# A lattice layer with 20 chunks through turned products and 12 through broadcast probabilities, and 35 fewer products of constants a pass

## The chip, the core and the metric

One Trainium2 chip, one core of it. The kernel is one program that is launched once. The metric is the device time in microseconds (us) of that launch. Engines: TensorE (PE in the profile, its weight loads PEld), VectorE (DVE), ScalarE (ACT), GpSimd (POOL), and SyncE (SP), which issues DMAs here. Each engine runs its own instructions in order; semaphores order them between engines.

## What is computed

The reference is a tower of four layers over 8 sequences of 256 tokens with 64 features, in float32:

```python
h = _L0_tok_ref(x, ...)                  # table of 64 tokens through two expert layers
h = h + _L0_attn_ref(_layernorm(h), ...) # 8 heads, sparse mask from edges
h = h + _L0_ffn_ref(_layernorm(h), ...)  # the lattice, below
h = h + _L1_attn_ref(_layernorm(h), ...) # 16 query heads, band of 128
h = h + _L1_ffn_ref(_layernorm(h), ...)  # 32 experts, the best one
h = h + _L2_attn_ref(_layernorm(h), ...) # causal, compressed q and kv
h = h + _L2_ffn_ref(_layernorm(h), ...)  # 8 experts with a capacity
h = h + _L3_attn_ref(_layernorm(h), ...)
h = h + _L3_ffn_ref(_layernorm(h), ...)  # attention of 4 heads, then 8 experts, the best two
```

The change works on the lattice, `_L0_ffn_ref`. For each token the 6 best of 64 experts are taken, and the token's features go through the 64x64 matrix of each, weighted by its probability:

```python
logits = jnp.einsum('bsd,ed->bse', x, gate_w)
top_logits, indices = jax.lax.top_k(logits, 6)
scores = jax.nn.softmax(top_logits, axis=-1)
W_sel = lattice_weights[indices]                       # 64 x 64 each
xW = jnp.einsum('bsd,bskde->bske', x, W_sel)
lattice_out = jnp.einsum('bske,bsk->bse', xW, scores)
```

followed by a projection, a residual and a layer norm.

## The kernel before

Four passes (`for i in range(PASSES)`) of two sequences each. The two sequences of a pass are the chains c = 0 and 1; each has two tiles t of 128 tokens. The stages of a pass are serial, since the residual h goes through all of them; the two chains overlap within a stage. Every order and every semaphore count is written by hand; the counts that one pass adds to a semaphore stand in A_PASS (L53), and `due(s, n)` adds those of the passes before.

The lattice is a sum over all 64 experts with probabilities that are zero but for six. The 64 matrices are 32 chunks of 128 rows (two experts each), held in SBUF as `lat` (from the piece "lattice"). The sum grows in one PSUM bank, `lat_sum` (L805), 64 outputs on either half of the partitions times 512 tokens. The chunks go one of two ways; LT = 4 (L52) says that the first 4 x 4 = 16 are turned and the other 16 are spread.

- Turned: in step x (tile t = x % 2, eight experts k8 = x // 2) VectorE multiplies the tokens' features by eight probabilities, one product of 128x512 a chain (L1755, into `zb`). TensorE turns it in four transposes a chain (L446 is the line of all transposes, L442 of all other matmuls), ScalarE copies the turned product into `zT` (L1212), and TensorE multiplies it by the chunks, four products a chain, in the iteration after (y = x - 1). VectorE's product x waits for the transposes of x - 2, TensorE's transposes of x wait for the copies of x - 2.
- Spread: the probabilities are turned (prob, 64 experts x 512 tokens), copied by ScalarE into p_rows (L1206), stored to DRAM by SyncE (L370, `prob_by_expert`), and read back in four groups g of four chunks. A group is two DMAs of 512 KB (L375), one for each half of the partitions: all 64 partitions of a half get the same four rows of 2 KB, those of the experts of one parity. They land in att and qT, buffers of the attentions. VectorE multiplies a group by the features of all tokens, `x_twice`, in two instructions of 128x1024 (L1746, spread_scaled), and TensorE multiplies it by its four chunks, 512 columns each (lattice_spread, L807).

VectorE's order is: products of steps 0 to 3; then, from x = 4 on, product x and the scaling of group x - 4 behind it. So the product of x = 5 is queued behind the scaling of group 0. TensorE's order in iteration x: the transposes of x, the products of y = x - 1, and for y = 4 to 6 the group y - 4; group 3 comes after the loop. ScalarE then copies `lat_sum` out (L1215).

`hold(j, n)` (L513) issues n products of the identity with itself into a PSUM region that nobody reads. They stand ahead of waits, where TensorE would be idle otherwise. `features` (L517) transposes normalized rows, `project` (L527) multiplies the result, copied by ScalarE (L1125, L1201), by a weight; it begins with hold(0, 2).

```python
if x >= 4:
    spread_scaled(x - 4)          # VectorE, L1757
...
if 4 <= y < 7:
    lattice_spread(y - 4)         # TensorE, L845
```

## Time and profile before

| | |
|---|---|
| median of 3 runs | 1218.47 us (1216.89 to 1220.55) |
| the profiled execution | 1222.37 us, its span 1220.5 us |
| PE busy in the span | 1106.5 us (91%) |
| DVE / ACT / POOL busy | 766.6 / 511.9 / 152.6 us |
| mean granted clock of TensorE | 0.985 of 2.4 GHz |

The span is the time from the first to the last instruction of the program. PE's 91% contains the products of constants and is no measure of useful work. The page's chain of work is followed back from the last instruction; the order of time and the windows show one stage at a time. A releaser in brackets, as [6.39 <-DMA ...], tells how long the engine was idle before the row and what ended that.

### The profile page before, as it was taken

What the parts mean: (1) busy time and instruction counts of PE and PEld (TensorE: products, weight loads), DVE (VectorE), ACT (ScalarE), POOL (GpSimd) and SP (SyncE); (2) the same over time, 40 slices, a digit from 0 to 9 for tenths busy, and PEclk for the clock granted to TensorE, in tenths of its full rate; (3) what the DMA queues carried; (4) which work ended last, traced back from release to release, by engine and by line L of the source; (5) the groups of instructions that cost most, each with busy time, mean ns of one, the idle gap of its engine ahead of it and who ended that gap; (6) DMA issues with size and microseconds to landing.
All of it is one profiled execution on the core that took longest, in us unless ns stands there. A gap on an engine that the chain in (4) does not pass through costs nothing.

```text
span 1220.5 us, 21299 instructions
## 1 busy us (share of the span) xinstructions
PE 1106.5 (91%) x8273; PEld 806.7 (66%) x8273; DVE 766.6 (63%) x2870; ACT 511.9 (42%) x1378; POOL 152.6 (12%) x152
## 2 busy tenths in 40 slices
PE   5898999999899899999899899999889899989988
PEld 4666675777558566676667676576756766667665
DVE  6866678446665678554565668744565657944565
ACT  5813288212533159421442328721253216932144
POOL 1010250001001051000001034000100107000010
PEclk8999999999999899999999999999999999999999
DMA  8006000000002400000000700000000330000000
GB/s 214 2 1 140 4 2 2 1 1 1 1 6 48 97 1 2 1 1 1 1 1 6 143 1 1 1 1 1 1 1 5 70 74 1 1 2 1 1 1 6
DMA packets 13505, 25.70 MB, mean 21 GB/s; under 512 B 3602, under 2 KB 4435, under 8 KB 13148
## 3 DMA queue, kind: packets, MB, share of 16 engines
q1 hardware_dynamic: 13404, 24.34, 9.2%
q8 instruction: 65, 1.06, 0.4%
q14 instruction: 36, 0.29, 0.1%
HBM read 23.29 MB, written 1.05 MB: 20 GB/s over the span
## 4 chain that ended last, share of the span: by engine, by line
PE 55%; DVE 25%; DMA 6%; POOL 6%; ACT 6%; issue 2%; SPq 1%; POOLq 0%; DVEq 0%
PE ps L442 43%; PE ps L446 12%; POOL rstd L407 5%; DMA qT<-prob_by_expert 4%; DVE att L1979 2%; DVE parts L1482 2%; ACT pr L1171 1%; DVE qT L1979 1%; ACT pT L1106 1%; DVE pr L1599 1%; DVE xc L1891 1%; POOL exs L414 1%; DMA vecs<-in_vecs 1%; SPq L375 1%; DVE mv L1486 1%
## 5 line engine op out<-in xcount | busy, mean ns | idle before, releaser
L442 PE MATMUL ps<-pack_early 128*128 128x128 f32 x2232 | 291.0, 280 | 0.2
L442 PEld LDWEIGHTS ps<-pack_early 128*128 128x128 f32 x2232 | 267.9, 193 | 16.3 <-issue 14.2
L407 POOL TENSOR_TENSOR rstd<-st,half 128x2 f32<-128x2 f32 x96 | 68.7, 729 | 965.9 <-DVE st L1489 846.1
L1145 ACT ACTIVATE pr<-ps,nb,exs 128x128 f32<-128x128 f32 (+1 forms) x256 | 127.1, 513 | 8.9 <-DVE nb L1589 8.9
L446 PE MATMUL ps<-pack_early,pr 128*128 128x128 f32 x536 | 79.1, 282 | 15.7 <-DVE pr L1599 7.7
L446 PEld LDWEIGHTS ps<-pack_early,pr 128*128 128x128 f32 x536 | 57.0, 141 | 43.0 <-DVE pr L1599 15.8
L1125 ACT ACTIVATE xT<-ps 64x256 f32<-64x256 f32 (+1 forms) x56 | 21.1, 379 | 145.0 <-PE ps L446 145.0
L1586 DVE TENSOR_REDUCE mx<-ps 128x2 f32<-128x256 f32 (+1 forms) x128 | 65.4, 553 | 20.6 <-POOL exs L414 11.6
L1599 DVE TENSOR_SCALAR pr<-pr,rr 128x128 f32<-128x128 f32 (+1 forms) x256 | 64.5, 316 | 2.3
L1212 ACT ACTIVATE zT<-ps 128x512 f32<-128x512 f32 x64 | 35.3, 598 | 67.0 <-PE ps L446 67.0
L442 PE MATMUL ps<-pack_late,xT 128*128 128x64 f32 (+4 forms) x288 | 59.3, 342 | 3.7 <-DVE sm L1785 3.7
L442 PE MATMUL ps<-kT,qT 64*128 64x128 f32 (+1 forms) x512 | 59.3, 350 | 0.0
L1136 ACT ACTIVATE prT<-ps 128x768 f32<-128x768 f32 x64 | 52.0, 812 | 14.5 <-PE ps L446 9.0
L446 PE MATMUL ps<-pack_early,zb 128*128 128x128 f32 x256 | 38.3, 298 | 19.6 <-DVE zb L1755 19.5
L442 PE MATMUL ps<-prT,vv 128*64 128x256 f32 (+1 forms) x512 | 55.5, 338 | 0.0
L414 POOL TENSOR_TENSOR exs<-qsum,half 128x4 f32<-128x4 f32 (+1 forms) x32 | 52.2, 1652 | 20.3 <-DVE qsum L1792 14.6
L1145 ACT ACTIVATION_READ_ACCUMULATOR pr<-ps,nb,exs 128x1 f32 x256 | 53.1, 207 | 0.0
L442 PEld LDWEIGHTS ps<-pack_late,xT 128*128 128x128 f32 (+1 forms) x288 | 38.3, 190 | 20.7 <-issue 12.6
L1171 ACT ACTIVATE pr<-ps,nb 128x128 f32<-128x128 f32 (+1 forms) x96 | 39.9, 432 | 26.3 <-DVE nb L1635 18.7
L446 PEld LDWEIGHTS ps<-pack_early,zb 128*128 128x128 f32 x256 | 30.3, 151 | 30.6 <-DVE zb L1755 29.0
L442 PE MATMUL ps<-pT,pack_late 128*64 128x256 f32 (+1 forms) x256 | 50.4, 389 | 0.0
L442 PEld LDWEIGHTS ps<-kT,qT 64*128 64x128 f32 x512 | 33.5, 186 | 20.3 <-issue 20.3
(337 smaller groups left out, 1999.4 us busy)
## 6 DMA issues: line engine op xcount, KB each, us to landing
att<-prob_by_expert SPq DMA_DIRECT2D x16, 512.0 KB, 8.5
qT<-prob_by_expert SPq DMA_DIRECT2D x16, 512.0 KB, 15.4
pack_late<-in_late SPq DMA_DIRECT2D x1, 2752.0 KB
pack_early<-in_early SPq DMA_DIRECT2D x1, 704.5 KB, 7.4
w<-in_late SPq DMA_DIRECT2D x2, 340.0 KB
pack_early<-in_early SPq DMA_DIRECT2D x1, 544.0 KB
att<-in_ids SPq DMA_DIRECT2D x1, 512.0 KB
prob_by_expert<-prT SPq DMA_DIRECT2D x4, 128.0 KB, 2.2
```

The lines of the kernel that those rows point to most:

```text
L407: nc.gpsimd.tensor_tensor(rstd[c][:, 0:2], st[c][:, 2, 0:2], half[:, 0:1].to_broadcast([P, 2]), ALU.pow).then_inc(rstd_ready, 1)
L414: nc.gpsimd.tensor_tensor(exs[c][:, t, lo:hi], qsum[c][:, t, lo:hi], half[:, 0:1].to_broadcast([P, hi - lo]), ALU.pow).then_inc(scales_rea ...
L442: return nc.tensor.matmul(o, l, r, start=start, stop=stop, **k)
L446: return nc.tensor.transpose(o, i, ident[0:k, 0:k])
L1136: a(prT[c][:], ps[:, 4 * c + 2:4 * c + 4, :].rearrange("p a b -> p (a b)")[:, 0:6 * P], ACT.Copy).then_inc(at_probsT, 1)
L1145: last = a(pr[c][:, 3 * P * e + at:3 * P * e + at + wd], bank(c, e)[:, at:at + wd], ACT.Exp, bias=nb[c][:, 2 * t + e:2 * t + e + 1], scale ...
L1171: last = a(pr[c][:, x:x + wd], bank(c, e)[:, at:at + wd], ACT.Exp, bias=nb[c][:, 2 * t + e:2 * t + e + 1], scale=scale(s, c, e, t), accum_ ...
L1212: a(zT[x % 2][c][:], bank(c, x % 2), ACT.Copy).then_inc(zT_ready, 1)
L1482: last[c] = done(v.bn_stats(parts[c][:, t, :], src[c][:, t, :]))
L1586: last[c] = done(v.tensor_reduce(mx[c][:, 2 * t:2 * t + 2], ps[:, 4 * c:4 * c + 2, at:at + wd], AX.X, ALU.max))
L1599: q = v.tensor_scalar(x, x, rr[c][:, 2 * t + e:2 * t + e + 1], None, ALU.mult)
L1979: q = v.scalar_tensor_tensor(hid[t][c][:, x * HIDDEN3:(x + 1) * HIDDEN3], bank(c, b)[:, HIDDEN3:2 * HIDDEN3], prob[c][:, t, x:x + 1], th[c ...
```

## The change

The lattice is split anew, 20 chunks turned (LT = 5, ten steps x) and 12 spread (three groups in att[0], att[1] and qT[0]). So that a group's rows lie next to each other in DRAM, VectorE writes the normalized probabilities in the order of parity, then pair, into `sel` (four instructions of 64 columns in place of two of 128 in `prob`); a DMA of the spread then reads one row of 8 KB for all 64 partitions in place of four of 2 KB. The products of the turned way read their probabilities from the new order. VectorE scales group g behind the product x = 7 + g; TensorE takes group 0 after y = 6, group 1 after y = 8, group 2 after the loop. Everywhere in the pass the number of products of constants is set anew: `project` has none unless told so, most others are shortened, and the features of L2_attn_in have two more (11).

```diff
-LT = 4
+LT = 5
...
-        spread = [b[:].rearrange("p a q -> p (a q)").rearrange("p (b n) -> p b n", b=4) for b in att + qT]
+        spread = [b[:].rearrange("p a q -> p (a q)").rearrange("p (b n) -> p b n", b=4) for b in att + qT[0:1]]
...
-            by_parity = p_dram.rearrange("(b a) n -> a b n", a=2)
...
-                for g in range(4):
+                for g in range(8 - LT):
                     for half_ in range(2):
-                        src = by_parity[half_:half_ + 1, 4 * LT + 4 * g:4 * LT + 4 * g + 4, :].to_broadcast([D, 4, 2 * T])
-                        sp.dma_start(spread[g][D * half_:D * half_ + D, :, :], src).then_inc(spread_ready[g], 16)
+                        at = 32 * half_ + 4 * LT + 4 * g
+                        src = p_dram[at:at + 4, :].rearrange("b n -> (b n)").unsqueeze(0).to_broadcast([D, 8 * T])
+                        sp.dma_start(spread[g][D * half_:D * half_ + D, :, :].rearrange("p b n -> p (b n)"),
+                                     src).then_inc(spread_ready[g], 16)
...
-            def project(n, lhs, weight, at=2, ready=feat_ready):
+            def project(n, lhs, weight, busy=0):
 
                 width = weight.shape[1]
-                hold(0, 2)
-                for c in CH:
-                    pe.wait_ge(ready, due(ready, nth(n, c)))
-                    for t in TILES:
-                        last = mm(bank(c, at)[:, t * width:(t + 1) * width], lhs[c][0:weight.shape[0], t * P:(t + 1) * P], weight)
+                hold(0, busy)
+                for c in CH:
+                    pe.wait_ge(feat_ready, due(feat_ready, nth(n, c)))
+                    for t in TILES:
+                        last = mm(bank(c, 2)[:, t * width:(t + 1) * width], lhs[c][0:weight.shape[0], t * P:(t + 1) * P], weight)
                     last.then_inc(proj_ready, 1)
...
-                        hold(c, 3)
+                        hold(c, 3 - c)
...
-                hold(0, 2)
...
-                            hold(2, 4)
+                            hold(2, 2)
...
-                    hold(3, 3)
+                    hold(3, 1 + c)
...
-                                  spread[g][:, q, :], start=False, stop=(g == 3 and q >= 2))
+                                  spread[g][:, q, :], start=False, stop=(g == 2 and q >= 2))
...
-                        last = turn(bank(1, 2)[0:D, (2 * c + t) * P:(2 * c + t + 1) * P], prob[c][:, t, :])
+                        last = turn(bank(1, 2)[0:D, (2 * c + t) * P:(2 * c + t + 1) * P], sel[c][:, t, :])
...
-                        if 4 <= y < 7:
-                            lattice_spread(y - 4)
-                lattice_spread(3).then_inc(lattice_all, 1)
-                hold(0, 3)
+                        if y in (6, 8):
+                            lattice_spread(y // 2 - 3)
+                lattice_spread(2).then_inc(lattice_all, 1)
+                hold(0, 2)
...
-                features("L1_attn_in", xn, busy=22)
+                features("L1_attn_in", xn, busy=20)
                 n = TURN["L1_attn_in"]
-                project(n, xT, wide("L1_wkv"))
+                project(n, xT, wide("L1_wkv"), busy=1)
...
-                        hold(3, 6 if t else 8)
+                        hold(3, 5 if t else 8)
...
-                hold(3, 4)
...
-                hold(2, 3)
...
-                hold(2, 3)
...
-                features("L2_attn_in", xn, busy=9)
-                hold(2, 2)
...
-                hold(2, 5)
+                hold(2, 3)
...
-                project(TURN["L3_moe_in"], xT2, w("L3_router"))
+                project(TURN["L3_moe_in"], xT2, w("L3_router"), busy=2)
...
-                            hold(3, 0 if c else 3)
+                            hold(3, 0 if c else 1)
...
-                    v.tensor_tensor(prob[c][:], prob[c][:], bcast(rr[c][:, 0:2], D), ALU.mult).then_inc(p_ready, 1)
+                    for t in TILES:
+                        q = v.tensor_scalar(sel[c][:, t, :].rearrange("p (a b) -> p b a", a=2),
+                                            prob[c][:, t, :].rearrange("p (b a) -> p b a", a=2), rr[c][:, t:t + 1], None, ALU.mult)
+                    q.then_inc(p_ready, 1)
...
-                        v.tensor_tensor(zb[x % 2][c][:], bcast_heads(xd[c][:, t, 0, :], 8),
-                                        bcast(prob[c][:, t, 8 * k8:8 * k8 + 8], D), ALU.mult).then_inc(z_ready, 1)
-                    if x >= 4:
-                        spread_scaled(x - 4)
+                        by_expert = sel[c][:, t, :].rearrange("p (a b) -> p b a", a=2)[:, 4 * k8:4 * k8 + 4, :]
+                        v.tensor_tensor(zb[x % 2][c][:].rearrange("p (b a) d -> p b a d", a=2),
+                                        xd[c][:, t, 0:1, :].unsqueeze(1).to_broadcast([P, 4, 2, D]),
+                                        by_expert.unsqueeze(3).to_broadcast([P, 4, 2, D]), ALU.mult).then_inc(z_ready, 1)
+                    if x >= 7:
+                        spread_scaled(x - 7)
```

What is left out of the diff: A_PASS and the semaphores' names follow the three groups; the wait of TensorE on `scaled` and the loop bounds are as before. The loop over c in `project` is only written again.

## Rows read from the trace of the kernel before

**Rows 1.** The page: the span, and the chain that ended last, by engine.
```profile
span 1220.5 us, 21299 instructions
...
PE 55%; DVE 25%; DMA 6%; POOL 6%; ACT 6%; issue 2%; SPq 1%; POOLq 0%; DVEq 0%
```

**Rows 2.** The page, DMA issues: out<-in, queue, operation, count, KB each, us to landing.
```profile
att<-prob_by_expert SPq DMA_DIRECT2D x16, 512.0 KB, 8.5
qT<-prob_by_expert SPq DMA_DIRECT2D x16, 512.0 KB, 15.4
...
att<-in_ids SPq DMA_DIRECT2D x1, 512.0 KB
```

**Rows 3.** Instructions that touch prob_by_expert: ns min/median/max, first and last start; who waited.
```profile
L370 SPq DMA_DIRECT2D prob_by_expert<-prT x4: 471/476/476, 99.4 to 963.7; - x4
...
  DVE att L1746: 28.8, 8
  DVE qT L1746: 7.5, 8
```

**Rows 4.** Line 1215, the lattice's sum copied out, same columns as rows 3.
```profile
L1215 ACT ACTIVATE pT<-ps x8: 378/380/383, 129.7 to 993.9; 128x256 f32<-128x256 f32 x8
```

**Rows 5.** Order of time, pass 2, lattice: start us, us, engine, line, count [idle before].
```profile
385.35 0.48 DVE L1739 TENSOR_TENSOR prob<-prob,rr 128x128 f32<-128x128 f32 x2
...
387.06 0.47 SPq L370 DMA_DIRECT2D prob_by_expert<-prT  x1
387.13 1.95 PE L446 MATMUL ps<-pack_early,zb 128*128 128x128 f32 x16
...
392.08 1.09 PE L446 MATMUL ps<-pack_early,zb 128*128 128x128 f32 x8
...
398.42 2.36 DVE L1746 TENSOR_TENSOR att<-att,pr 128x1024 f32<-128x1024 f32 x2 [6.39 <-DMA att<-prob_by_expert]
400.69 1.29 DVE L1755 TENSOR_TENSOR zb<-xd,prob 128x512 f32<-128x512 f32 x2
...
401.43 1.97 PE L446 MATMUL ps<-pack_early,zb 128*128 128x128 f32 x8 [5.19 <-DVE zb L1755]
...
403.23 2.36 DVE L1746 TENSOR_TENSOR att<-att,pr 128x1024 f32<-128x1024 f32 x2 [1.25 <-DMA att<-prob_by_expert]
...
408.05 2.36 DVE L1746 TENSOR_TENSOR qT<-qT,pr 128x1024 f32<-128x1024 f32 x2 [1.25 <-DMA qT<-prob_by_expert]
...
413.18 1.89 PE L442 MATMUL ps<-qT,pack_late 128*64 128x512 f32 x8
...
417.70 0.66 ACT L1215 ACTIVATE pT<-ps 128x256 f32<-128x256 f32 x2 [4.74 <-PE ps L442]
```

**Rows 6.** Windows: busy us (count) by engine, granted clock, DMA share, GB/s.
```profile
394.00:410.00 16.00, 10.81 (x90) 7.71 (x88) 9.09 (x10) 3.37 (x6) 0.00 (x0) 0.79 1.05 213
7.00:10.00 3.00, 0.11 (x1) 0.11 (x2) 2.86 (x15) 2.99 (x8) 0.00 (x0) 1.00 0.99 185
20.00:26.00 6.00, 5.12 (x32) 3.67 (x30) 2.58 (x12) 2.85 (x8) 0.00 (x0) 0.73 0.96 379
```

**Rows 7.** Windows, same columns as rows 6: L2's counts, pass 2 and pass 1.
```profile
542.00:545.40 3.40, 3.40 (x27) 3.19 (x26) 2.55 (x27) 0.34 (x3) 0.00 (x0) 0.50 0.00 0
...
253.90:256.60 2.70, 2.69 (x31) 2.41 (x31) 2.38 (x26) 0.52 (x3) 0.00 (x0) 1.00 0.04 9
```

**Rows 8.** Order of time, pass 2: before a projection, then L1's expert layer.
```profile
379.75 0.38 ACT L1201 ACTIVATE xT<-ps 64x256 f32<-64x256 f32 x1 [7.26 <-PE ps L446]
...
380.23 0.61 PE L442 MATMUL ps<-pack_early 128*128 128x128 f32 x4
...
380.68 1.00 PE L442 MATMUL ps<-pack_late,xT 128*128 128x64 f32 x8
...
512.82 1.05 PE L442 MATMUL ps<-pack_early 128*128 128x128 f32 x8
...
514.67 0.36 ACT L1255 ACTIVATE mTb<-ps 32x256 bf16<-32x256 f32 x1
...
515.55 2.35 DVE L1828 TENSOR_TENSOR pT<-pT,ps 128x1024 f32<-128x1024 f32 x2 [4.37 <-PE ps L442]
```

More of the change, by code:

```diff
@@ L56 @@
     "lattice_sum": 2 * 2 * LT, "lattice_p": 2, "lattice_p_turned": 1, "lattice_p_rows": 1, "lattice_p_stored": 16, "lattice_twice": 2,
-    "lattice_spread_first": 32, "lattice_spread_second": 32, "lattice_spread_third": 32, "lattice_spread_fourth": 32,
-    "lattice_scaled": 8, "lattice_all": 1, "l1_q_proj": 8, "qk_turned": 6, "l1_turned": 4, "at_scores": 24, "at_turned": 24,
+    "lattice_spread_first": 32, "lattice_spread_second": 32, "lattice_spread_third": 32,
+    "lattice_scaled": 6, "lattice_all": 1, "l1_q_proj": 8, "qk_turned": 6, "l1_turned": 4, "at_scores": 24, "at_turned": 24,
     "at_av": 24, "l1_outT_ps": 1, "l1_outT": 1, "l1_out": 1, "f1_turned": 2, "f1_sel": 2, "f1_maskTb": 2, "f1_maskT": 2, "f1_mask": 2, "f1_hid": 2,
@@ L290, in build @@
             sem("lattice_" + n) for n in ("p", "p_turned", "p_rows", "p_stored", "twice", "scaled", "all")]
-        spread_ready = [sem("lattice_spread_" + n) for n in ("first", "second", "third", "fourth")]
+        spread_ready = [sem("lattice_spread_" + n) for n in ("first", "second", "third")]
         at_scores, at_bias, at_probs, at_turned, at_probsT, at_av, at_out = [
@@ L939, in _ @@
                 last.then_inc(f1_rows, 1)
-                features("L2_attn_in", xn, busy=9)
-                hold(2, 2)
+                features("L2_attn_in", xn, busy=11)
                 for c in CH:
```

## The prediction

> **What bounds the kernel now.** I read the page first, then who waited for the transfers, then the second pass in order of time, then windows of DMA and clock. The page gives 1220.5 us of span; PE stands for 55% of the chain that ended last and DMA for 6% [rows 1]. So the kernel is one long serial chain, four passes of about 288 us, and what counts in a stage is which wait ends last there. The only DMA work inside a pass is the spread of the lattice's probabilities: eight transfers of 512 KB a pass [rows 2]. VectorE stood 28.8 + 7.5 = 36.3 us waiting for them, some 9 us a pass [rows 3].
>
> The second pass shows how [rows 5]. SyncE issues the store of the probabilities at A = 387.06; TensorE begins to turn products at 387.13. The products of steps 0 to 4 are made, then VectorE meets spread_scaled(0), whose transfer has not landed: it stands 6.39 us, until 398.42, and step 5, which does not need the transfer, is queued behind it. TensorE runs dry and stands 5.19 us until 401.43. The groups then land about 4.8 us apart (398.42, 403.23, 408.05), and each drags one product step behind it. ScalarE copies the sum out at 417.70, that is A + 30.6. The first pass gives 129.7 - 99.4 = 30.3, the last 993.9 - 0.3 - 963.7 = 29.9 (the 0.3 because the last start is the second of two copies) [rows 3, 4]. The lattice stage is bound by DMA.
>
> **Are wide rows faster?** In the stretch of the spread 213 GB/s are moved, the 16 engines full (share 1.05). Nothing else moves then. In the setup, where 64-partition loads ran whose rows are 8 KB and more (the token ids among them: 512 KB to 64 partitions, one 8 KB row for all [rows 2]), the core moved 185 GB/s at a share of 0.99; where the 128-partition load with rows of 21.5 KB ran, 379 [rows 6]. So it is the 64 partitions and not the row of 2 KB that goes with the half rate, and I take 4.8 us a megabyte again, no gain from 8 KB rows; bounds from the same rows, 185 to 213 GB/s (5.7 to 4.9 us a MB), and 379 (2.8 us) on the good side.
> The Trainium skill, SBUF — State Buffer, section Door 1: The DMA port swizzle, says that partitions 0 to 63 reach only 8 of the 16 ports, some 218 GB/s at most, whatever the row; the trace agrees with its 213. Its section "Can I just issue two DMAs to hit both halves?" says that two transfers to the two halves don't run side by side; by it, too, the new transfers keep the old rate, and had the rule been false and wide rows ran at 379, the sum below would be 0.3 to 0.5 us a pass lower, as TensorE then binds alone.
>
> **The change, lattice stage.** Removed: two of eight transfers, one group of scaling, one of 512-column products. Added: two steps x, each 8 turns and 8 products in both chains, 4 DVE products and 4 copies. The first scaling moves from behind step 4 to behind step 7.
> - TensorE's own work, at the rates of the warm stretch: from 387.13 to 392.08 it did five half steps (turn 0, 1, 2, products 0, 1), 0.99 us each [rows 5]. Ten steps are 20 half steps, 19.8 us; product half steps right before a group are a little shorter (about 0.85). A group of spread products is 1.89 busy [rows 5]; issued back to back I take 1.75, three are 5.3. Sum 25.1, so the sum is ready at A + 25.2.
> - The transfers: group 2 landed at A + 16.15 here. After it come in series one scaling (2.36 [rows 5]), the two products of step 9 (1.29 [rows 5]), the rest of the turn (0.5), products 8 (0.9), spread(1) (1.75), products 9 (0.9), spread(2) (1.9): 9.6, so A + 25.8. Group 3 is needed by about A + 22; among eight transfers it landed at 408.05, A + 21.0, and with six it is no later. Landing 0.4 to 1 us earlier in other passes gives A + 25.2 to 25.4.
> - So TensorE and the transfers end nearly together, and TensorE's 5.2 us hole is gone: 30.3 becomes 25.6, minus 4.7 a pass. VectorE has room: a step costs it 1.29 of TensorE's 2.0 us; in the last three steps 3.65, against 3.75.
> - The copy of the probabilities in expert order (two TENSOR_TENSOR of 128 columns in 0.48 [rows 5]) becomes four TENSOR_SCALAR of 64; starts 0.2 us apart, +0.4 us before everything: no cover, it stands ahead of the transpose and the first product. The permuted read of the weights in the product L1755 is not in this trace; both operands are still one element a time, bounds: the 0.65 it takes now, and half as much again (0.97, 1.9 a step), which TensorE's 2.0 still covers. I take no cost.
> - Queue of SyncE: two issues fewer; behind them stands only the store of the result.
> Net 4.3 a pass, 17 us. With 185 GB/s instead of 213, group 2 lands 1.5 us later: net 2.8 a pass, 11 us.
>
> **The change, products of constants** (a "hold", ident times ident, costs two PE records, 0.23 us). 35 fewer a pass, net. One pays only where the holds end after the operand is ready. Three kinds:
> - Two holds ahead of a projection. Row: the xT copy of chain 0 ends at 379.75 + 0.38 = 380.13, the holds run from 380.23, the products start at 380.68 instead of about 380.2 [rows 8]. Chain 1's copy lands 0.7 us behind chain 0's, so a part is kept: 0.3 to 0.45. This stands at L0_attn_out, L0_ffn_in, L1_ffn_in, L2_attn_in, L3_qkv_in: 1.8 a pass; the one hold less at L1_attn_in, where TensorE is the bound after, 0.23. At L3_moe_in nothing changes.
> - The expert layer of L1, 10 holds. Four start at 512.82, but ScalarE's relu is what the masks wait behind: its last mask copy for chain 1 ends at 514.67 + 0.36; the z products start at 515.55 [rows 8]. Masks can start 0.4 us earlier on top of the projection's 0.35: 0.4. The other removed holds there had cover.
> - Single trims: 0.4 around a0_avT, 0.2 before lattice_out, 0.2 in the opening of L3. Those ahead of banded, before the second turn of q and in the MoE give 0: GpSimd's powers, VectorE and a table load end last there. Two holds added at L2_attn_in lie in idle time.
> Sum 3.3 a pass, 13 us; bounds 2 to 3.9 a pass (8 to 16).
>
> **Clock.** Half clock (1.2 GHz) is granted in stretches after TensorE had been idle or nearly so. One costs what the stage is bound by TensorE: the products of constants ahead of the L2 counts and the counts themselves fill 3.4 us at 0.50 (second pass), and as many took less than 2.7 at 1.00 (first pass) [rows 7]; the difference, with what it delays, I put at 1.3 us. The four lattice holes go, but stages that the holds had filled become thinner. I put in +1 us, bounds -2 to +12.
>
> Sum: -17 - 13 + 1 = -29. The profiled execution took 1222.4 us (span 1220.5 and 1.9 around it), so 1193.4 for its like; the median of the runs is 1218.5, 3.9 lower, and the forecast goes by it: 1189.5, say **1190**.
>
> **Rivals.**
> 1. Holds were hidden anyway: only the lattice pays, 1218.5 - 17 = 1201. Against it: the row of the projection is plain and repeats. Chance 0.10.
> 2. The clock drops in the thinned stages: say 2 or 3 more stretches a pass at 1.3 us, +12: 1202. For it: one such drop in the L2 router in one pass of four, with all its holds in place. Chance 0.12.
> 3. The transfers get slower, to 150 GB/s: group 2 at about A + 18.8, end A + 28.4, net 1.5 a pass: 1218.5 - 6 - 13 + 1 = 1200. Chance 0.08. The same mechanism carried on is the **slower** case: one 8 KB row that 64 rows of descriptors read at once, only 4 descriptors an engine and transfer, comes to half the rate, 107 GB/s. Group 2 lands at 2.2 + 2.7 + 19.6 = A + 24.5, end A + 34.1: +4.2 a pass with the 0.4, +17, less 13 of holds: 1222. It decides from about 113 GB/s down. Against it: the 185 GB/s of the setup. Chance 0.03.
> 4. The change doesn't do what it says, the lattice still ends with the transfers because the glitches (group 1 at A + 11.3) move to group 2: at most 1 us a pass, inside the range.
>
> **How the numbers follow.** Forecast (1183 to 1197) 0.67, rivals 1 to 3 as above. Range: 1183 (lattice 4.7, holds 3.9 a pass) to 1203, which takes in rivals 1 to 3. Smaller than 0.3% (3.7 us) is about what a measurement can't tell from no change. Faster is the forecast and rivals 1 to 3, less a hundredth for all going badly at once: 0.96; of the slower case, which ends near the bound, I count a third as same with that hundredth: same 0.02, slower 0.02.
>
> **What would show it.** Right: VectorE's wait for prob_by_expert under 2 us a pass; no TensorE hole over 1 us between step 0 and the copy L1215; L370 to L1215 about 25.6; DMA still 185 to 215 GB/s in that stretch; granted clock 1.00 in it. Wrong: a rate near 380 (then wide rows help, and the time hardly moves); an L370 to L1215 over 28; half-clock stretches in the expert layer of L1.

## The result, and the profile after

The changed kernel took 1203.2 us (median of 4 runs, 1199.25 to 1203.54) against 1218.6 us before: a ratio of 0.986, 95% interval 0.984 to 0.988. That is 15.4 us faster, where 28.5 had been forecast. It lies at the upper edge of the range (1183 to 1203), outside the 1183 to 1197 that the forecast itself stood for, and within about a microsecond of the second rival (1202). Most of what follows is about the missing 13 us.

The page of the changed kernel, span and chain by engine, and then the instructions that touch prob_by_expert, in the columns of [rows 3] (the spread is issued on line 375 now, the store on 369):

```profile
span 1201.4 us, 21115 instructions
...
PE 61%; DVE 24%; ACT 6%; POOL 6%; issue 2%; DMA 1%; SPq 0%; POOLq 0%; DVEq 0%
```

```profile
L369 SPq DMA_DIRECT2D prob_by_expert<-prT x4: 460/461/471, 98.7 to 949.0; - x4
...
  DVE qT L1745: 3.7, 4
  DVE att L1745: 1.3, 2
```

```profile
L1211 ACT ACTIVATE pT<-ps x8: 377/381/384, 124.3 to 974.9; 128x256 f32<-128x256 f32 x8
```

DMA has gone from 6% of the chain [rows 1] to 1%. VectorE waits 5.0 us for the spread where it waited 36.3 [rows 3]. From the store to the copy of the sum (L1211) the first pass takes 124.3 - 98.7 = 25.6 us, the last 974.9 - 0.3 - 949.0 = 25.6; it was 30.3 and 29.9 [rows 3, 4]. Forecast: 25.6.

The second pass in order of time, the stretch that answers to [rows 5] (start us, us, engine, line, count, idle before):

```profile
380.24 0.76 DVE L1736 TENSOR_SCALAR sel<-prob,rr 128x64 f32<-128x64 f32 x4
...
393.24 2.35 DVE L1745 TENSOR_TENSOR att<-att,pr 128x1024 f32<-128x1024 f32 x2
...
397.38 1.89 PE L443 MATMUL ps<-att,pack_late 128*64 128x512 f32 x8
397.46 2.36 DVE L1745 TENSOR_TENSOR att<-att,pr 128x1024 f32<-128x1024 f32 x2 [0.66 <-DMA att<-prob_by_expert]
...
401.52 2.36 DVE L1745 TENSOR_TENSOR qT<-qT,pr 128x1024 f32<-128x1024 f32 x2 [0.49 <-DMA qT<-prob_by_expert]
...
405.78 1.89 PE L443 MATMUL ps<-qT,pack_late 128*64 128x512 f32 x8
...
407.71 0.66 ACT L1211 ACTIVATE pT<-ps 128x256 f32<-128x256 f32 x2 [4.69 <-PE ps L443]
```

VectorE's waits for a transfer are 0.66 and 0.49 us where one was 6.39. TensorE's hole of 5.19 us is gone. The four operations of the new layout take 0.76 where two took 0.48 [rows 5].

Windows of the changed kernel (columns of [rows 6]). First the spread, then the opening of the banded attention in pass 2 and in pass 4, from the first bias of the softmax to the fifth, then L1's expert layer in pass 2 and in pass 4, from the copy of the router's logits to the z products:

```profile
387.00:392.00 5.00, 5.00 (x60) 4.15 (x57) 2.77 (x5) 2.17 (x4) 0.00 (x0) 1.00 1.04 220
...
388.00:404.00 16.00, 16.00 (x176) 12.07 (x175) 13.22 (x16) 7.55 (x14) 0.00 (x0) 1.00 0.75 160
...
440.56:453.40 12.84, 11.87 (x86) 8.40 (x87) 8.59 (x31) 10.06 (x35) 10.18 (x5) 0.87 0.00 1
1007.46:1018.93 11.47, 10.37 (x86) 7.34 (x87) 8.54 (x31) 10.06 (x35) 10.05 (x5) 1.00 0.01 1
500.04:507.97 7.93, 6.91 (x29) 5.39 (x30) 1.92 (x18) 3.07 (x6) 0.00 (x0) 0.78 0.00 0
1065.56:1071.81 6.25, 5.23 (x29) 4.21 (x30) 1.93 (x19) 3.08 (x6) 0.00 (x0) 1.00 0.00 0
501.10:504.40 3.30, 3.30 (x10) 2.58 (x9) 1.30 (x15) 0.65 (x1) 0.00 (x0) 0.50 0.00 0
```

TensorE is busy in all of the lattice's 16 us at a clock of 1.00, against 0.79 with a hole before [rows 6]. But elsewhere the same 86 products take 12.84 us in one pass and 11.47 in another, and the same 29 take 7.93 or 6.25. The dear ones hold a stretch at 0.50 (1.2 GHz). The banded opening has one in passes 1 to 3 (159.7, 443.1 and 726.4 us), the expert layer in all four (217.8, 501.1, 784.4 and, ending in the copy of its output, 1074.5). Before, neither place had one. Both are places from which the change took holds. Two more stretches lie right behind the lattice, in passes 3 and 4 (695.6 and 978.9 us); the keys' projection behind them comes 0.1 us later than in passes 1 and 2.

**The account.** The setup is the same code in every kernel here, and in these profiles it took 72.6 to 78.5 us. So I count from the first copy of a transposed softmax in pass 1 (L1189 of the changed kernel) to the end of the span, and call it "the passes": before 1220.5 - 78.5 = 1142.0, after 1201.4 - 78.5 = 1122.9, a gain of 19.1. (Between medians it is 15.4: the profiled execution of before was itself 3.9 above its median, as the prediction says, and that of after was at its median.) The stretches at half clock cost 1.36 + 1.37 + 1.34 us in the banded opening and three times 1.69 and once 1.48 in the expert layer, against the same code at full clock: 10.6 us. Without them the gain would be 29.7, about what was forecast. Whether they are really worth that, and whether the holds are their cause, is what the experiments had to show.

### The profile page after: what moved, and what is told of

The parts are those of the page before. It is cut to its first block, busy times and chain, and to the rows that moved or that the text cites. A ratio compares the mean times of both kernels' runs of the same rounds, so it can differ in the third digit from the quotient of the medians.

```text
span 1201.4 us, 21115 instructions
## 1 busy us (share of the span) xinstructions
PE 1094.5 (91%) x8153; PEld 789.1 (66%) x8153; DVE 768.7 (64%) x2886; ACT 519.9 (43%) x1394; POOL 153.8 (13%) x152
## 4 chain that ended last, share of the span: by engine, by line
PE 61%; DVE 24%; ACT 6%; POOL 6%; issue 2%; DMA 1%; SPq 0%; POOLq 0%; DVEq 0%
PE ps L443 46%; PE ps L447 14%; POOL rstd L408 5%; DVE att L1980 2%; ACT pr L1167 1%; DVE parts L1478 1%; DVE qT L1980 1%; ACT pr L1141 1%; DMA vecs<-in_vecs 1%; DVE xc L1892 1%; DVE mv L1482 1%; ACT pT L1102 1%; DVE xn L1517 1%; DVE att L1778 1%; DVE pT L1829 1%
## 5 line engine op out<-in xcount | busy, mean ns | idle before, releaser
L443 PE MATMUL ps<-pack_early 128*128 128x128 f32 x1952 | 254.2, 281 | 0.2
L443 PEld LDWEIGHTS ps<-pack_early 128*128 128x128 f32 x1952 | 234.2, 194 | 15.1 <-issue 13.4
L1582 DVE TENSOR_REDUCE mx<-ps 128x2 f32<-128x256 f32 (+1 forms) x128 | 65.4, 553 | 25.1 <-PE ps L443 12.7
L443 PE MATMUL ps<-pack_late,xT 128*128 128x64 f32 (+4 forms) x288 | 62.8, 348 | 3.9 <-DVE sm L1786 3.7
L1208 ACT ACTIVATE zT<-ps 128x512 f32<-128x512 f32 x80 | 43.0, 596 | 40.7 <-PE ps L447 40.7
L1755 DVE TENSOR_TENSOR zb<-xd,sel 128x512 f32<-128x512 f32 x80 | 50.4, 687 | 9.2 <-PE ps L447 9.0
L443 PE MATMUL ps<-w,xT 64*128 64x340 f32 x256 | 42.1, 467 | 6.2 <-DVE att L1980 6.2
## 6 DMA issues: line engine op xcount, KB each, us to landing
qT<-prob_by_expert SPq DMA_DIRECT2D x8, 512.0 KB, 13.3
```

The lines of the kernel that those rows point to most:

```text
L443: return nc.tensor.matmul(o, l, r, start=start, stop=stop, **k)
L1208: a(zT[x % 2][c][:], bank(c, x % 2), ACT.Copy).then_inc(zT_ready, 1)
L1582: last[c] = done(v.tensor_reduce(mx[c][:, 2 * t:2 * t + 2], ps[:, 4 * c:4 * c + 2, at:at + wd], AX.X, ALU.max))
L1755: v.tensor_tensor(zb[x % 2][c][:].rearrange("p (b a) d -> p b a d", a=2), xd[c][:, t, 0:1, :].unsqueeze(1).to_broadcast([P, 4, 2, D]), by_ ...
```

## The experiments

Beside each run stands "the passes" of its profile, counted as above. Runs of the kernel before on the same chip had medians of 1220.2 (the first four), 1218.5 (the next four) and 1219.0 (the last three).

| run | median us | ratio (95%) | the passes us |
|---|---|---|---|
| changed kernel | 1203.2 | 0.986 (0.984 to 0.988) | 1122.9 |
| e1 lattice only | 1202.1 | 0.984 (0.981 to 0.987) | 1124.6 |
| e2 expert holds back | 1197.4 | 0.980 (0.977 to 0.983) | 1120.3 |
| e3 banded holds back | 1191.7 | 0.975 (0.973 to 0.978) | 1117.3 |
| e4 both back | 1191.4 | 0.976 (0.973 to 0.979) | 1116.5 |
| e5 changed kernel again | 1199.9 | 0.985 (0.982 to 0.988) | 1121.1 |
| e6 both back, 2 KB rows | 1192.9 | 0.979 (0.976 to 0.981) | 1114.0 |
| e7 both back, 42 others gone | 1207.0 | 0.990 (0.988 to 0.992) | 1132.6 |
| e8 mixed | 1188.7 | 0.976 (0.974 to 0.979) | 1113.5 |
| e9 holds only | 1213.0 | 0.995 (0.993 to 0.997) | 1134.7 |
| e10 e8, one more group | 1211.6 | 0.993 (0.991 to 0.995) | 1137.2 |
| e11 e8, short transfers | 1189.1 | 0.975 (0.973 to 0.977) | 1110.8 |

**The lattice alone (e1).** The changed kernel with every hold as before:

```diff
-                project(TURN["L0_attn_out"], xT, w("L0_Wo"))
+                project(TURN["L0_attn_out"], xT, w("L0_Wo"), busy=2)
...
+                hold(3, 4)
                 for c in CH:
                     pe.wait_ge(f1_sel, due(f1_sel, c + 1))
...
```

> The lattice part of the change alone: 20 chunks turned, 12 spread, 8 KB rows, with every product of constants (hold) as in the kernel before. My theory, that the lattice pays as forecast and that the thinned holds gained about 13 us and lost about 11 of them again to a lower granted clock, expects 1218.5 - 17 = 1201.5 us (1199 to 1204), that is about the changed kernel's own 1203, and no half-clock stretch in the opening of the banded attention nor in the expert layer of L1. The rival that the lattice pays less than the stage shows, because a gain there is given back later, expects 1205 or more. The rival that the lattice's new occupancy is what lowers the clock later in the pass expects the half-clock stretches of the changed kernel here too, and about 1211.

Measured: 1202.1 us; the passes 1142.0 - 1124.6 = 17.4 us shorter, 17 forecast. The banded opening took 11.47 us and the expert layer 6.52 in all four passes, with no stretch at half clock in either. So the lattice pays what was reckoned, and does not bring the changed kernel's stretches with it. But it has stretches of its own: one right behind the lattice in each of the four passes (from 125.6, 408.9, 692.2 and 975.5 us), where the kernel before had one in pass 3 alone. Windows of pass 2, ahead of it and in it:

```profile
405.50:408.90 3.40, 3.40 (x23) 2.86 (x22) 0.44 (x2) 0.34 (x2) 0.00 (x0) 1.00 0.00 0
408.93:412.33 3.40, 3.40 (x18) 3.40 (x18) 3.20 (x22) 0.00 (x0) 1.79 (x2) 0.50 0.00 0
```

From the copy of the sum to the first square of the keys this run takes 13.3 us in every pass; the kernel before took 13.02, 12.75, 13.29 (the pass with the stretch) and 12.75, some 1.4 us less in all.

It also means that the 35 holds left out gained next to nothing in the changed kernel: it is only 1.7 us of passes ahead of this one.

**Holds put back (e2, e3, e4).** The comments in this diff and in that of e7 do not stand in the kernel.

```diff
+                hold(3, 4)             # e2, e4: ahead of the selection's turn
                 for c in CH:
                     pe.wait_ge(f1_sel, due(f1_sel, c + 1))
...
+                hold(2, 3)             # e2, e4: ahead of the masks, and again ahead of the outputs
...
+                hold(0, 2)             # e3, e4: ahead of the first banded scores
...
-                            hold(2, 2)
+                            hold(2, 4) # e3, e4
```

> The changed kernel with the ten holds of the L1 expert layer put back (four ahead of the turn of the selection, three ahead of the masks, three ahead of the outputs); all else as changed. Theory clock: the four half-clock stretches in that layer go, the steps from the route copy to the z products and the y copy fall back by 1.42 us in three passes and 1.2 in the fourth, 5.5 us together: 1203.2 - 5.5 = about 1197.7 us (1196 to 1200). Rival, these holds only cost issue time and the slower steps have another cause: 1203 to 1205, with the half-clock stretches still there.

Measured: 1197.4 us, as expected (1196 to 1200). The expert layer took 6.73 us in three passes; in the first it took 8.42, with a stretch at half clock in spite of the holds. The stretches in the banded opening, whose holds were not put back, stayed in the first pass only. New ones stand at L2's counts in passes 2 and 4 (from 527.7 and 1090.9 us), at 1.2 us each. So the number came out right, but not all by its theory: this profile's passes are 2.6 us shorter than the changed kernel's, where 5.5 had been reckoned, and its setup is 3.9 us shorter (74.6 for 78.5).

> The changed kernel with the four holds at the opening of the banded attention put back (two ahead of its first scores, two more ahead of the variances); all else as changed. Theory clock: the half-clock stretches at that opening (three passes of four) go, and 1.36 us in each of three passes with them: 1203.2 - 4.1 = about 1199 us (1198 to 1201). Rival, holds there cost time and the clock falls anyway: 1203 to 1205.

Measured: 1191.7 us, where 1199 had been expected: more than the theory said. The windows of this run: the banded opening; the expert layer to the z products; and the expert layer on to its output in pass 1 and in pass 2.

```profile
434.61:446.08 11.47, 11.13 (x94) 8.24 (x95) 8.54 (x31) 10.06 (x35) 10.05 (x5) 1.00 0.00 1
492.70:498.96 6.26, 5.24 (x29) 4.22 (x30) 1.93 (x19) 3.08 (x6) 0.00 (x0) 1.00 0.00 0
209.79:221.54 11.75, 10.01 (x52) 6.21 (x52) 4.27 (x20) 3.10 (x6) 0.00 (x0) 0.90 0.00 0
492.70:503.34 10.64, 8.89 (x52) 5.83 (x52) 4.28 (x20) 3.10 (x6) 0.00 (x0) 1.00 0.01 2
```

The banded opening is back at 11.47 us at 1.00, with eight more records of holds in it. The expert layer lies at 6.25 in all four passes although its ten holds are still left out; its stretches now fall later, in passes 1 and 3 only, and cost 1.1 us a time. The same two passes have one at L2's counts (from 243.0 and 806.2 us), at another 1.1. So the falls are not independent: restoring the clock in one place moved when the next stage came and which of its stretches fell. Of the 11.7 us between this run's ratio and that of e5, the passes explain 3.8 to 5.6 (against e5's profile and against the first one of the changed kernel); the rest lies between executions and in the setup.

> The changed kernel with the fourteen holds of both places put back, the other twenty-one still left out. Theory clock, if the two effects add: 1203.2 - 5.5 - 4.1 = about 1193.6 us (1191 to 1196), which is the forecast's 1190 but for the terms that were a little too high. Rival, the lowered clock of one stage has only moved and will turn up in a stage behind it (L2 or L3): 1198 or more, with new half-clock stretches there.

Measured: 1191.4 us, as the clock theory says (1191 to 1196). Two stretches at half clock are left that cost something: 1.1 us at L2's counts in pass 4, as the kernel before had in pass 2 [rows 7], and 1.4 us at L0's route in pass 3. None turned up in L3. The rival, that the lowered clock only moves, is right in part: e2 and e3 had two stretches each at L2's counts, where the changed kernel has none, at 1.1 to 1.2 us a time. That is less than what went.

**The changed kernel again (e5)**, with no edit.

> The changed kernel as it is, beside the variants, on the chip and against the runs of the kernel before that they have. The banded holds put back had given 1191.7 where I expected 1199; their profile shows that the expert layer came back with them (1.69 us in three passes) and that the setup ended 5.4 us earlier than in the changed kernel's profile. If the changed kernel is slower by its passes alone (its four passes sum 1085.0 against 1079.4 with the banded holds back), this run gives about 1197 us and the rest of the difference was the other chip; if the setup's loss belongs to it too, 1202 to 1204 again.

Measured: 1199.9 us and 0.985, between the two readings, and the same ratio as the first time. Its profile has the plainest pair of all, the banded opening in passes 1 and 3 of one execution, same code, same 86 products:

```profile
155.00:166.48 11.48, 10.38 (x86) 7.35 (x87) 8.55 (x32) 10.07 (x35) 10.05 (x5) 1.00 0.01 2
718.43:734.15 15.72, 14.95 (x86) 10.56 (x87) 8.77 (x31) 10.07 (x35) 10.09 (x5) 0.67 0.01 1
```

4.2 us lie between them; the dear one ran at a mean clock of 0.67. From the first copy of a transposed softmax to that of the next pass, pass 1 took 280.0 us and pass 3 286.1 (pass 3 has a stretch in the expert layer too).

**2 KB rows (e6).** e4 with the layout by expert undone:

```diff
-                    for t in TILES:
-                        q = v.tensor_scalar(sel[c][:, t, :].rearrange("p (a b) -> p b a", a=2), ...
+                    v.tensor_tensor(prob[c][:], prob[c][:], bcast(rr[c][:, 0:2], D), ALU.mult).then_inc(p_ready, 1)
...
-                        src = p_dram[at:at + 4, :].rearrange("b n -> (b n)").unsqueeze(0).to_broadcast([D, 8 * T])
+                        src = by_parity[half_:half_ + 1, 4 * LT + 4 * g:4 * LT + 4 * g + 4, :].to_broadcast([D, 4, 2 * T])
```

> The kernel with the fourteen holds of the opening of the banded attention and of the L1 expert layer put back, and the layout by expert undone: the probabilities are scaled in place by one operation a chain (as before), the store keeps the old order, and the twelve... now six transfers a pass read rows of 2 KB instead of one of 8 KB; 20 chunks turned and 12 spread stay. My theory that the 64 partitions and not the rows set the rate: a group of two transfers still takes 4.8 to 4.9 us, the copy of the sum comes 0.4 us earlier a pass for the two operations saved, 1191.35 - 1.6 = 1189.7 us (1188 to 1192). Rival, the 8 KB rows carry the gain: a group 1 us or more later, 1194 or more.

Measured: 1192.9 us, not to be told from e4. Its trace is finer than its time: each of the two stages of the lattice is a little shorter, 5.40 us for 5.58 up to the copy of the turned probabilities and 26.11 for 26.21 from there to the copy of the sum, 0.28 a pass instead of the 0.4 expected. The transfers, in windows of e6 and then of the changed kernel, both with the queue full throughout:

```profile
384.00:395.00 11.00, 11.00 (x123) 8.26 (x118) 8.55 (x11) 4.67 (x9) 0.00 (x0) 1.00 1.05 215
385.00:396.00 11.00, 11.00 (x119) 8.27 (x119) 9.01 (x12) 5.15 (x10) 0.00 (x0) 1.00 1.04 211
```

```profile
672.00:683.00 11.00, 11.00 (x123) 8.26 (x120) 8.89 (x12) 4.81 (x9) 0.00 (x0) 1.00 1.02 217
```

211 to 215 GB/s with 2 KB rows, 217 with 8 KB rows: a difference of 1 to 3%, and nobody waits for it. The wide rows are no part of the gain.

**42 idle holds taken out (e7).** e4, less holds in whose place TensorE has nothing to do:

```diff
-                hold(0, 22)            # ahead of the turn of L0_ffn_in
...
-                features("L1_attn_in", xn, busy=20)
+                features("L1_attn_in", xn, busy=0)
```

> The kernel with the fourteen holds put back (1191.35), less 42 holds that wait for nobody: the 22 ahead of the turn of L0_ffn_in and the 20 ahead of the turn of L1_attn_in, both in stretches where VectorE's norm ends last. By operands alone nothing comes later or earlier: rival, 1190 to 1192. Theory clock: TensorE idles for 5 us ahead of the lattice's route and ahead of the keys' and queries' projections of L1, where it is the bound afterwards; half-clock stretches appear there in most passes, 1 to 2 a pass at 1.3 us: 1191.4 + 5 to 10 = 1196 to 1202 us.

Measured: 1207.0 us, 15.6 more than e4, beyond even the clock theory's 10; the passes are 16.1 longer. The windows around both places in pass 2 (the route and the start of the lattice, then L1's projections), and below them the first place in e4:

```profile
368.40:378.60 10.20, 7.74 (x35) 7.16 (x36) 6.99 (x46) 1.81 (x6) 1.37 (x2) 0.50 0.00 0
412.80:419.50 6.70, 3.12 (x14) 2.64 (x15) 3.69 (x23) 0.76 (x2) 2.12 (x3) 0.50 0.01 4
```

```profile
363.70:373.90 10.20, 9.01 (x72) 7.81 (x71) 7.88 (x48) 2.26 (x7) 1.37 (x2) 1.00 0.00 0
```

No operand comes earlier or later by these holds; nobody waits for them. What they hold up is the clock: without them both places run at 0.50, and the passes are 4 us longer each. So products which do nothing buy time here.

**Mixed (e8).** e6 without the four holds ahead of the selection's turn.

```diff
-                hold(3, 4)
                 for c in CH:
                     pe.wait_ge(f1_sel, due(f1_sel, c + 1))
```

> A version meant to be the quickest: the changed kernel with the four holds at the opening of the banded attention, and of the ten in the L1 expert layer only the six in front of the masks and outputs (the four in front of the selection's turn left out, which cost 0.2 to 0.5 us a pass when put back), and the layout by expert undone as in the run beside it. Theory: the clock stays up as with all ten, z products at 6.3 to 6.5 us instead of 6.73: 1189.7 - 4 x 0.3 = about 1188.5 us (1186 to 1191). Rival, those four holds are what keeps the clock up: stretches in the expert layer in some passes, 1191 to 1194.

Measured: 1188.7 us, the shortest median of all. By its ratio it can't be told from e3 and e4; from the changed kernel it can (0.976 against 0.986 and 0.985), by 11 to 15 us. The expert layer took 6.25 us in all four passes without a stretch at half clock.

**Holds alone (e9).** The kernel before with the changed kernel's counts of holds and nothing else.

> The other part of the change alone: the lattice as in the kernel before (16 chunks turned, 16 spread, eight transfers, 2 KB rows), every count of holds as in the changed kernel. Theory: at full clock these 35 fewer holds a pass give 12 us, and the clock takes about 10 back in the opening of the banded attention and in the L1 expert layer, whatever the lattice is: 1218.5 - 2 = 1216.5 us (1212 to 1219), with half-clock stretches at those two places. Rival, the lattice's new occupancy is what brings the clock down behind it: then here the stretches are missing and the time is about 1207.

Measured: 1213.0 us, 6.0 less than before, inside the range, and nearer to the clock theory (1216.5) than to its rival (1207). The stretches at half clock are there in the same two places, without the new lattice, but in four passages instead of seven: the banded opening and the expert layer in pass 1, the expert layer in passes 2 and 4. So the new lattice is not needed for them. How many fall depends on more than the holds.

**The transfers (e10, e11).** e8 with one more group ahead of the others, into a buffer that nobody reads, and e8 with the first two groups cut to half from the second pass on:

```diff
+                for half_ in range(2):
+                    src = by_parity[half_:half_ + 1, 4 * LT:4 * LT + 4, :].to_broadcast([D, 4, 2 * T])
+                    sp.dma_start(spread_more[D * half_:D * half_ + D, :, :], src).then_inc(spread_ready[0], 16)
```

```diff
+                        m = 4 if g == 2 or i == 0 else 2
...
-                        sp.dma_start(spread[g][D * half_:D * half_ + D, :, :], src).then_inc(spread_ready[g], 16)
+                        sp.dma_start(spread[g][D * half_:D * half_ + D, 0:m, :], src).then_inc(spread_ready[g], 16)
```

> The quickest version so far (1188.65) with two more transfers of 512 KB a pass ahead of the six, into a buffer that nobody reads; the first group's scaling waits for them too. All groups land 4.9 us later. Theory (the forecast's chain: the second group's landing, scaling and products end at A + 25.8, TensorE's own work at A + 25.2): the transfers bind with no slack, +4.5 to 4.9 us a pass, 1188.65 + 19 = 1207 us (1205 to 1209). Rival, TensorE alone binds and the transfers have a few us of slack: +2 to 3.5 us a pass, 1197 to 1203.

> The quickest version so far (1188.65) with the transfers of the first and second group halved in passes two to four (256 KB each; the other half of those buffers is left as it was, so part of the probabilities' spread is left out of the result). The second group lands 4 to 5 us earlier, the third 5 us. Theory: TensorE alone binds then, 0.3 to 0.5 us a pass sooner, 1188.65 - 1.2 = 1187.5 us (1186 to 1189): this is what transfers at double rate would be worth now. Rival, the transfers still hold the stage up by more than the sum says: 1185 or less.

The store with who waited, and the copy of the sum (columns of [rows 3, 4]); first e10, then e11, then e8:

```profile
L371 SPq DMA_DIRECT2D prob_by_expert<-prT x4: 472/475/476, 94.6 to 954.9; - x4
...
  DVE att L1748: 23.2, 8
  DVE qT L1748: 2.5, 4
```

```profile
L1217 ACT ACTIVATE pT<-ps x8: 377/381/384, 126.3 to 986.7; 128x256 f32<-128x256 f32 x8
```

```profile
L370 SPq DMA_DIRECT2D prob_by_expert<-prT x4: 467/475/476, 97.4 to 937.4; - x4
...
  DVE qT L1745: 2.0, 1
  DVE att L1745: 0.2, 1
```

```profile
L1214 ACT ACTIVATE pT<-ps x8: 378/381/384, 122.9 to 963.2; 128x256 f32<-128x256 f32 x8
```

```profile
L370 SPq DMA_DIRECT2D prob_by_expert<-prT x4: 471/475/476, 93.1 to 933.1; - x4
```

```profile
L1213 ACT ACTIVATE pT<-ps x8: 377/381/385, 118.6 to 959.8; 128x256 f32<-128x256 f32 x8
```

e10 took 1211.6 us, 23 more than e8 where 19 was expected: from store to copy 31.7 and 31.5 us, 6.1 more a pass for groups that landed about 5 later. All of the lateness comes through, and more than 1 us on top. The chain of the forecast, from the second group's scaling (A + 20.4 here) with 9.6 us behind it, ends at A + 30.0, as was expected; the rest goes with the clock. TensorE waits for the late groups and the product behind them, and each pass has a stretch at half clock at the end of the stage. The turn of step 9 and the products of step 8, in pass 3 of e10 and then of e8:

```profile
692.44 1.97 PE L450 MATMUL ps<-pack_early,zb 128*128 128x128 f32 x8 [3.15 <-DVE zb L1757]
694.34 1.60 PE L446 MATMUL ps<-zT,pack_late 128*64 128x128 f32 x16
```

```profile
672.05 1.09 PE L446 MATMUL ps<-pack_early,zb 128*128 128x128 f32 x8
...
673.08 1.09 PE L442 MATMUL ps<-zT,pack_late 128*64 128x128 f32 x16
```

That is 1.4 us more for the same work, so more than 1 us of the 6.1 is clock and not transfer. e11 took 1189.1, the same as e8: 122.9 - 97.4 = 25.5 and 963.2 - 0.3 - 937.4 = 25.5, as in the first pass, whose transfers were whole. e8 itself takes 25.5 in the first pass, but 959.8 - 0.3 - 933.1 = 26.4 in the last, where its second group was scaled from A + 16.8 on, later than in its other passes (A + 14.7 to 15.9). So TensorE alone ends the stage, at 25.5, as long as no group is late, and the transfers sit right at the edge: quicker ones bring nothing in three passes of e8 and 0.9 us in the fourth, later ones cost all of it.

e11 is also the one profile with all four passes at full clock throughout (its only stretch lies in the setup, before the passes); its passes take 1110.8 us. Adding 4 x 0.28 for the layout by expert gives 1111.9 for the changed kernel at full clock, an estimate: e11 also has ten more holds than the changed kernel, and at full clock these cost nothing that shows (11.47 us in the banded opening and 6.25 in the expert layer with them and without).

## Why the prediction was right about the lattice and the holds, and wrong about the sum

With that last number the account can be drawn up, in us of the passes:

| term | forecast | measured | from |
|---|---|---|---|
| lattice | -17 | -17.4 | e1 against before |
| 35 holds a pass less, from e1 as it ran to full clock | -13 | -12.7 | 1111.9 - 1124.6 |
| clock | +1 | +11.0 | 1122.9 - 1111.9 |
| sum | -29 | -19.1 | after against before |

(The 17.4 are made of 17.75 up to the copy of the sum, 4.1 to 4.9 a pass, less 1.4 at the keys' projection of L1 behind it, plus the 1.1 of a stretch at half clock that before had in L2's counts and e1 had not.)

The first two rows are not free of the clock. e1 lost some 1.9 us to its four stretches behind the lattice (13.3 us up to the keys, against a mean of 12.84 in the three passes of before without one), and before lost 1.6, 0.5 to its one stretch there and 1.1 at L2's counts. With these moved to the clock's row the terms are, as an estimate, -17.7 for the lattice, -10.8 for the holds and +9.4 for the clock, the same sum.

**The lattice: right, with a few figures off.** L369 to L1211 is 25.6 us. No TensorE hole over 1 us is left, VectorE waits 1.25 us a pass, the rate is 217 to 220 GB/s (185 to 215 was written) and the clock is 1.00. That the transfers and TensorE end nearly together is what e10 and e11 show from both sides. TensorE's own work was put at 25.2 and is 25.5; so faster transfers would have brought nothing in most passes rather than 0.3 to 0.5 us a pass. The layout was put at 0.4 a pass and costs 0.28. One rival was priced too low: at 150 GB/s it puts the second group at A + 18.8, counted from the issue, but counted from the A + 16.15 of the row, as the forecast and its case of 185 GB/s are, it would land near A + 20.3.

**Wide rows bring no speed: right.** The Trainium skill, SBUF — State Buffer, section Door 1: The DMA port swizzle, puts a transfer to 64 partitions at about 218 GB/s at most, and the traces agree: 217 to 220 with 8 KB rows, 211 to 215 with 2 KB.

**The holds: the sum within its bounds, the places partly not.** 10.8 to 12.7 us stand against 13 (8 to 16). Between e1 and full clock the projections gave 0.80 a pass around L0_attn_out (0.76 forecast with a0_avT), 0.65 at L1's expert layer with its projection (0.75), 0.38 at L2_attn_in (0.35) and 0.58 at L3 (0.56). From the copy of the lattice's sum to the keys, before lattice_out and at L1_attn_in, 0.43 was forecast; e1 shows 0.62, but ran at half clock there. Against the passes of before that did not, it is 0.1 to 0.35 (12.67 us for 12.75 and 13.02). At L0_ffn_in, counted from ScalarE's copy of chain 0, the first copy of logits came 0.37 sooner but the second, chain 1's, only 0.15 (it stood 0.45 us behind the first and stands 0.67 behind it now), and the copy of the turned probabilities, with the new layout in it, 6.70 us behind that copy where e1 had 6.86: of the 0.36 there 0.16 was kept. At L2_attn_in a further 0.34 at the next turn was given back in the attention behind it. Those ahead of the banded attention gave 0 at full clock, as forecast (11.47 us with them and without).

**The step that failed: "I put in +1 us, bounds -2 to +12."** It measured +11.0, or +9.4 with before's own stretches taken off. The size of one stretch was fair, 1.3 us forecast: the rows give 1.68 (7.93 - 6.25), 1.37 (12.84 - 11.47), 1.1 (11.75 - 10.64). The Trainium skill, TensorE: Matmul & The Clock Gate, section "HAM oscillation — how this bites in real kernels", puts the loss at half of the time spent at half clock. By it a stretch of 3.4 us costs 1.7, and the trace agrees in the expert layer (1.68); elsewhere a stretch cost less: 1.37 and 1.1 in the rows above, 0.3 to 0.6 behind e1's lattice. What was wrong was the number of stretches. The text had half clock follow upon idle or nearly idle stretches of TensorE, but ahead of those in the banded opening and the expert layer it was busy for three quarters of the time (rows below). And it reckoned that the lattice's falls would go and named "thinner" stages without counting any. The lattice's stretches did go, but they had cost next to nothing, since the stage ended with the transfers [rows 6]. The dear new ones came in stages where TensorE is the bound, seven of them. The rival that said so gave 2 to 3 a pass, +12 and 1202 us, and had been given 0.12; the half-clock stretches in L1's expert layer stood under "Wrong" and are there. What spoke for it was weighed too lightly: a kernel that is all one chain through TensorE and fills its idle time with products of constants, of which the profile could not say which were cover and which were waste.

**The rival "holds hidden anyway" (1201)** gives nearly the same time, and without e4, e7, e8 and e11 would have passed for the answer. It is refuted: e8 keeps the lattice, gives back only ten of the holds, and takes 1188.7 us where e1 took 1202.1 (1.1 of that is the older layout), so the gain is there when the clock stays up.

**What stays open.** (1) Which passages fall. Before the stretch of pass 2 TensorE was busy for 2.23 of 3.00 us, and at the same place in pass 4 also, where none followed:

```profile
1006.90:1009.90 3.00, 2.23 (x20) 2.04 (x20) 1.81 (x6) 2.08 (x8) 2.12 (x2) 1.00 0.00 0
1063.52:1066.52 3.00, 2.22 (x14) 1.74 (x15) 1.50 (x8) 0.75 (x2) 0.53 (x1) 1.00 0.00 0
498.00:501.00 3.00, 2.22 (x14) 1.74 (x15) 1.50 (x8) 0.76 (x2) 0.53 (x1) 1.00 0.00 0
440.00:443.00 3.00, 2.23 (x20) 2.04 (x20) 1.81 (x6) 2.08 (x8) 2.12 (x2) 1.00 0.00 0
```

The rows above show pairs of places that are alike to 0.01 us and followed by 1.00 in pass 4 and by 0.50 in pass 2; in e3, with the holds back, the same place of pass 2 was busy for 3.00 of 3.00 us and kept its clock. Nor is idle time needed: ahead of e1's stretches behind the lattice TensorE was busy all the time (3.40 of 3.40 us, shown with e1). So the idle time ahead of a stage does not say by itself whether the clock falls; something else decides too, perhaps when the stage comes, and no run here varied only that. (2) The setup took 72.6 to 78.5 us with one and the same code, and e8 and e11, the same up to the second pass, had 73.1 and 77.4; its spread is part of what lies between runs, and one profile of each kernel does not say whether any kernel favours the short one.

## What to carry to other kernels

Products of constants in TensorE's idle time have two prices: the issue time in front of a ready operand, which the trace shows, and the clock of the stage behind, which it shows only once they are gone. Take out those that end after their operand is ready (the projections' here), leave those that nobody waits for, and after each removal read the granted clock of the stage behind over all repetitions, since one clean pass proves nothing. When a stage is brought from waiting for transfers to being bound by TensorE, test both sides once, by a longer and by a shorter transfer: here the shorter one brought 0 in most passes and the longer one cost 6.1 us a pass, more than 1 us of it through the clock.

## What the runs showed of the hardware that was not expected

- TensorE's clock fell to half with no long idle time ahead of it: 2.23 busy of 3.00 us ahead of the banded opening, 2.22 of 3.00 ahead of the expert layer. Behind the lattice in e1 it fell with no idle time at all ahead, 3.40 busy of 3.40, in all four passes.
- Half clock can stay through a stage that binds: in e5 10.1 us of unbroken TensorE work (window 721.50 to 731.60, below) ran at 0.50.
- 42 products of constants a pass that nobody waited for were worth 15.6 us of 1191.

```profile
721.50:731.60 10.10, 10.10 (x50) 7.14 (x47) 5.44 (x20) 5.78 (x21) 7.33 (x4) 0.50 0.01 2
```
